# Attention-to-feed-forward transition of an eight-core transformer layer: value-bias products as fillers, output sums turned in another step, another order of two units

## The edit

1. `sum_bias`, one product at each of the steps 31 to 38, moves to the steps UNITS+3 (three products) and UNITS+5 (five), where `keep_busy` issued 6 and 10 products. Its sum goes to bank 3, and `total_bias` runs behind the loop.
2. `turn_out` of groups 0 to 2 runs as a whole at step 22 of the group, behind the first value burst of the next one, where it ran in halves at steps 20 and 21. `turn_rows` moves from 23 to 25 and `copy_rows` from 24 to 26. Group 3 keeps steps 20 and 23.
3. `finish` normalises in one operation of 128 partitions in place of four of 32; `turn_rows` is 16 products of 32 x 32 in place of four transposes; the rows of the output weights are ordered to match.
4. In the transition, PE does two of the four parts of `fc2(0, 0)` ahead of `project_out(1)`, has 8 more `keep_busy` products, and turns unit 0's rows ahead of `fc2(0, 1)`, with `values(0, 0, 1)` ahead of unit 1's turn. DVE, ACT and POOL follow that order. The Silu table is loaded at step UNITS, and POOL's residual of unit 1 waits for `ht_lo`.

```diff
--- before.py
+++ after.py
@@ -185,7 +185,7 @@
         PR = [sb(f"a_probs{kt}", [P, GP, N], F32) for kt in range(TT)]
         OT = sb("a_o_t", [P, N], F32)
         RDA = sb("a_recip_den", [P, TT, GP], F32)
-        OX = sb("a_o_rows", [ROWS, GP, TOK, DA], F32)
+        ON = sb("a_o_rows", [P, GP, TT * DA], F32)
         OCT = sb("a_o_cols", [P, N], F32)
 
 
@@ -356,7 +356,8 @@
         LATE_BATCHES = 3
         LAST_STEP = UNITS + 9
         POOL_FROM = 3
-        FILL = {UNITS + 3: 6, UNITS + 5: 10, UNITS + 7: 6}
+        BIAS = {UNITS + 3: range(0, 3), UNITS + 5: range(3, NP)}
+        FILL = {UNITS + 7: 6}
         FFN_STEP = 41
 
         def unit_at(k, stage):
@@ -367,6 +368,10 @@
 
             g, rest = divmod(k - offset, GP * TT)
             return g if rest == 0 and 0 <= g < NG else None
+
+        def after_group(k, steps):
+
+            return at_step(k, (20 if k >= UNITS else 22) + steps)
 
         def score_bank(n):
 
@@ -559,6 +564,8 @@
 
             def residual(layer, c):
                 pool.wait_ge(F.xn_ready, F.count(layer, c))
+                if (layer, c) == (0, 1):
+                    pool.wait_ge(F.ht_lo, F.count(layer, c))
                 nc.gpsimd.tensor_tensor(F.XR[c][:], F.XN[c][:], B2H[:].unsqueeze(1).broadcast_to([P, TU, P]), ALU.add)\
                     .then_inc(F.xs_ready, 1)
                 pool.wait_ge(F.xs_ready, F.count(layer, c))
@@ -636,8 +643,8 @@
             for j in range(0, NP, 2):
                 query_weights_lo(j)
             roots(0, 1)
+            root3(0, 0)
             residual(0, 1)
-            root3(0, 0)
             bias_out(0, 0)
             root3(0, 1)
             bias_out(0, 1)
@@ -789,8 +796,10 @@
                 for p in range(GP):
                     bl, hl = divmod(p, HL)
                     at = (hl * BPG + bl) * ROWS
-                    last = nc.tensor.transpose(pX[:, at:at + ROWS], OX[:, p].rearrange("r j d -> r (j d)"),
-                                               IDENT[0:ROWS, 0:ROWS])
+                    for m in range(TT):
+                        rows = slice(m * ROWS, (m + 1) * ROWS)
+                        last = nc.tensor.matmul(pX[rows, at:at + ROWS], ON[rows, p, :], IDENT[rows, rows],
+                                                start=True, stop=True)
                 last.then_inc(oc_turned, 1)
 
             def project_out(c):
@@ -799,7 +808,7 @@
                 pe.wait_ge(later_in, 16)
 
                 if c == 0:
-                    pe.wait_ge(bias_total, 1)
+                    pe.wait_ge(stacked, 2 * NG)
                 else:
                     pe.wait_ge(exp_done, UNITS)
                 for k in range(TU):
@@ -838,15 +847,16 @@
                     nc.tensor.matmul(to, W1H[:, w], F.HTL[c][:], start=False, stop=True, skip_group_check=True)\
                         .then_inc(F.fc1_done, 1)
 
-            def fc2(layer, c):
+            def fc2(layer, c, parts=range(FT)):
                 to = F.out_banks[c]
-                for t in range(FT):
+                for t in parts:
                     pe.wait_ge(F.silu_done, F.count(layer, c, FT, t + 1))
                     for k in range(TU):
 
                         last = nc.tensor.matmul(to[:, k * P:(k + 1) * P], F.Y[c][:, t, k * P:(k + 1) * P], W2[:, t, :],
                                                 start=(t == 0 and k == 0), stop=(t == FT - 1), skip_group_check=True)
-                last.then_inc(F.fc2_done, 1)
+                if FT - 1 in parts:
+                    last.then_inc(F.fc2_done, 1)
 
             def turn_xt(layer, c):
                 _, b = F.banks[c]
@@ -878,8 +888,8 @@
 
                 pe.wait_ge(bias_wide, 1)
                 pe.wait_ge(b_w_in, 48)
-                pe.wait_ge(stacked, 2 * NG)
-                nc.tensor.matmul(bank[7][:, 0:P], BVW[:, j, :], WO[:, j, :], start=(j == 0), stop=(j == NP - 1))\
+                pe.wait_ge(exp_done, UNITS)
+                nc.tensor.matmul(pS[1][:, 0:P], BVW[:, j, :], WO[:, j, :], start=(j == 0), stop=(j == NP - 1))\
                     .then_inc(bias_sum, 1)
 
             def project_b(i, qk):
@@ -1036,15 +1046,16 @@
                 for kt in range(TT):
                     if (g := at_step(k, 6 + 4 * kt)) is not None:
                         pv(g, kt)
-                for half in range(2):
-                    if (g := at_step(k, 20 + half)) is not None:
+                if (g := after_group(k, 0)) is not None:
+                    for half in range(2):
                         turn_out(g, half)
-                if (g := at_step(k, 23)) is not None:
+                if (g := after_group(k, 3)) is not None:
                     turn_rows(g)
-                if 0 <= (j := k - (FFN_STEP - 10)) < NP:
-                    sum_bias(j)
+                if k in BIAS:
+                    for j in BIAS[k]:
+                        sum_bias(j)
                 if k in FILL:
-                    keep_busy(FILL[k], pS[1])
+                    keep_busy(FILL[k], pS[0])
                 if k == FFN_STEP + 2:
                     project_out(0)
                 if k == FFN_STEP + 10:
@@ -1056,19 +1067,21 @@
                     fc1_hi(0, 0, 1)
                     fc1_lo(0, 0, 1)
 
+            fc2(0, 0, range(0, 2))
             project_out(1)
-            fc2(0, 0)
+            fc2(0, 0, range(2, FT))
+            keep_busy(8, pS[0])
             turn_h(0, 1)
-            keep_busy(8, pS[1])
+            keep_busy(8, pS[0])
             for part in range(2):
                 fc1_hi(0, 1, part)
             for part in range(2):
                 fc1_lo(0, 1, part)
+            turn_xt(0, 0)
             fc2(0, 1)
-            turn_xt(0, 0)
             values(0, 0, 0)
+            values(0, 0, 1)
             turn_xt(0, 1)
-            values(0, 0, 1)
 
             pe.wait_ge(F.xt_hi, F.count(0, 1))
             project_b(0, 0)
@@ -1291,18 +1304,20 @@
                         less(u, qk)
                 if (g := at_step(k, 18)) is not None:
                     copy_out(g)
-                if (g := at_step(k, 24)) is not None:
+                if (g := after_group(k, 4)) is not None:
                     copy_rows(g)
                 if k == FFN_STEP + 11:
                     copy_ht(0, 0)
+                if k == UNITS:
+                    load_table(ACT.Silu)
                 if k == UNITS + 3:
                     for t in range(FT):
                         silu(0, 0, t)
             copy_ht(0, 1)
             for t in range(FT):
                 silu(0, 1, t)
+            turn_hi(0, 0)
             load_table(ACT.Exp)
-            turn_hi(0, 0)
             copy_v(0, 0, 0)
             turn_hi(0, 1)
             copy_v(0, 0, 1)
@@ -1412,12 +1427,9 @@
                 nc.vector.reciprocal(RDA[:], o[:, :, 32:36]).then_inc(o_recip, 1)
                 dve.wait_ge(o_recip, g + 1)
                 wait(dve, oc_turned, g)
-                for m in range(4):
-                    part = slice(32 * m, 32 * m + 32)
-                    dst = OX[:, :, m:TOK:4, :].rearrange("r h k d -> r k h d")
-                    last = nc.vector.tensor_tensor(dst, o[part, :, 0:32].rearrange("p k (h d) -> p k h d", h=GP),
-                                                   RDA[part].unsqueeze(3).broadcast_to([32, 4, GP, DA]), ALU.mult)
-                last.then_inc(o_done, 1)
+                nc.vector.tensor_tensor(ON[:].rearrange("r h (k d) -> r k h d", d=DA),
+                                        o[:, :, 0:32].rearrange("p k (h d) -> p k h d", h=GP),
+                                        RDA[:].unsqueeze(3).broadcast_to([P, 4, GP, DA]), ALU.mult).then_inc(o_done, 1)
 
             def x_middle(c):
                 a, _ = F.banks[c]
@@ -1493,7 +1505,7 @@
             def total_bias():
                 dve.wait_ge(bias_sum, NP)
                 dve.wait_ge(wide_in, 16)
-                nc.vector.tensor_tensor(BOV[:], bank[7][:, 0:P], wide("bo"), ALU.add).then_inc(bias_total, 1)
+                nc.vector.tensor_tensor(BOV[:], pS[1][:, 0:P], wide("bo"), ALU.add).then_inc(bias_total, 1)
 
             def zero_rows(stack):
 
@@ -1612,7 +1624,7 @@
                         stack(u, qk)
                 if (g := at_step(k, -3)) is not None:
                     add_max(g)
-                if (g := at_step(k, 21)) is not None:
+                if (g := after_group(k, 1)) is not None:
                     finish(g)
                 if k == FFN_STEP + 3:
                     x_middle(0)
@@ -1623,25 +1635,24 @@
                     norm_x(0, 0)
                 if k == FFN_STEP + 12:
                     split_h(0, 0)
-                if k == FFN_STEP + 1:
-                    total_bias()
                 if k == FFN_STEP + 14:
                     zero_rows(K2)
                     pick_rows()
                 if k == UNITS + 2:
                     zero_rows(Q2)
+            total_bias()
             x_middle(1)
             unit_statistics(1, F.stats, F.stats_done)
             statistics(0, 1)
```

(8 more changed lines are left out.)

## The program it belongs to

```python
x = x + attn_a(layernorm(x))      # 16 heads of 8, rotary
x = x + ffn(layernorm(x))         # 128 -> 512 -> 128, silu, weights dequantised
x = x + attn_b(layernorm(x))      # 16 heads of 64, causal
x = x + ffn(layernorm(x))

# attn_a
attn = softmax(einsum('abhqd,abhkd->abhqk', q, k) * scale)
out = einsum('abhqk,bhkd->abhqd', attn, v)
out = swapaxes(out, 1, 2).reshape(B, N, D) @ proj_w.T + proj_b
# attn_b
z = einsum('bhst,bhta->bsha', pattern, einsum('bsd,hda->bhsa', r, Wv) + bv)
out = einsum('bsha,had->bsd', z, Wo) + bo      # bv reaches out only as the constant sum_h bv[h] @ Wo[h]
# ffn
h = (x - mu) * rsqrt(var + EPS) * gamma + beta
out = x + 0.5 * (silu(h @ w1 + b1) @ w2 + b2)
```

## The kernel as it stood

| what | us |
|---|---|
| median of 3 runs (lowest, highest) | 241.27 (240.66, 242.55) |
| the profiled execution, own time | 241.24 |
| its span, slowest core | 239.2 |
| spans of the 8 cores | 236.2 to 239.2 |
| PE busy | 219.2 (92%) |
| DVE busy | 162.3 (68%) |
| ACT busy | 144.9 (61%) |
| POOL busy | 112.4 (47%) |
| PE's share of the chain that ended last | 64% |

### Its profile

The page is one execution under the profiler, slowest core; times in us unless marked ns, Lnnn a source line. Parts: engine busy times, 40 slices in busy tenths (PEclk is TensorE's granted clock), DMA queues, the critical chain, the costliest instruction groups (busy, mean ns, idle before and its releaser), DMA issues.

```text
span 239.2 us, 4468 instructions; the slowest of 8 cores (236.2 to 239.2 us)
## 1 busy us (share of the span) xinstructions
PE 219.2 (92%) x1528; PEld 148.5 (62%) x1528; DVE 162.3 (68%) x389; ACT 144.9 (61%) x252; POOL 112.4 (47%) x188
## 2 busy tenths in 40 slices
PE   6698799899999999989689799999999999888995
PEld 6576475554646553528566566666768585655985
DVE  2697979987898675634655874858668584907561
ACT  2035332576865657666369789796877868555062
POOL 8473567999900005700530063738274554732062
PEclk9999979999999999999999999999999999999999
DMA  5999401010010000000001202354453626250001
GB/s 133 251 260 285 154 0 45 3 44 1 3 44 1 3 0 3 0 3 1 0 0 32 59 0 47 18 71 26 64 32 55 45 52 62 34 36 3 0 0 47
DMA packets 9926, 11.46 MB, mean 48 GB/s; under 512 B 1392, under 2 KB 7280, under 8 KB 9776
## 3 DMA queue, kind: packets, MB, share of 16 engines
q1 hardware_dynamic: 9904, 11.17, 24.8%
HBM read 6.32 MB, written 0.26 MB: 28 GB/s over the span
## 4 chain that ended last, share of the span: by engine, by line
PE 64%; SPq 10%; DVE 10%; ACT 6%; DMA 5%; issue 4%; POOL 0%; DVEq 0%; ACTq 0%
PE bank L761 7%; PE bank L726 6%; PE bank L770 6%; PE bank L968 6%; PE bank L920 4%; PE bank L954 4%; DMA b_q<-b_k 3%; PE bank L956 3%; PE bank L995 3%; ACT b_k L1231 3%; PE bank L847 2%; SPq L433 2%; SPq L415 2%; PE bank L937 2%; DMA a_probs<-b_recip_den 1%
## 5 line engine op out<-in xcount | busy, mean ns | idle before, releaser
L1401 DVE TENSOR_REDUCE a_neg_max<-bank 128x1 f32<-128x512 f32 x64 | 41.9, 684 | 8.6 <-PE bank L726 8.3
L1178 ACT ACTIVATE a_probs<-bank 128x512 f32<-128x512 f32 x64 | 36.3, 600 | 18.3 <-PE bank L761 17.3
L584 POOL TENSOR_SCALAR_AFFINE_SELECT a_probs<-a_probs 128x256 f32<-128x256 f32 x32 | 13.4, 419 | 47.7 <-ACT a_probs L1250 45.9
L557 POOL TENSOR_TENSOR f_rstd<-f_var,minus_half 128x2 f32<-128x2 f32 x8 | 5.5, 705 | 47.6 <-DVE f_var L1448 47.6
L954 PE MATMUL bank<-b_q,b_k 128*128 128x512 f32 (+1 forms) x64 | 22.3, 359 | 1.1 <-ACT a_probs L1250 0.6
L1520 DVE SCALAR_TENSOR_TENSOR b_k<-bank,later_consts,b_k 64x512 fp32r<-64x512 f32 x16 | 12.0, 748 | 16.1 <-ACT b_k L1231 16.0
L1231 ACT ACTIVATE b_k<-bank,later_consts 64x512 fp32r<-64x512 f32 x32 | 21.9, 684 | 0.8
L920 PE MATMUL bank<-b_k,b_q 128*128 128x256 f32 (+1 forms) x64 | 19.2, 361 | 1.2 <-ACT b_k L1231 0.3
L732 PE MATMUL bank<-a_select 128*128 128x256 f32 x126 | 20.2, 291 | 0.0
L732 PEld LDWEIGHTS bank<-a_select 128*128 128x128 f32 x126 | 18.3, 194 | 2.7 <-ACT a_select L1269 0.8
L956 PE MATMUL bank<-b_q,b_k 128*128 128x512 f32 (+1 forms) x64 | 19.6, 324 | 0.0
(11 more groups left out here) (192 smaller groups left out, 521.2 us busy)
## 6 DMA issues: line engine op xcount, KB each, us to landing
b_q<-b_q SPq DMA_DIRECT2D x8, 256.0 KB, 3.5
x_all<-in_x_all SPq DMA_DIRECT2D x3, 512.0 KB, 9.7
a_probs<-b_recip_den SPq DMA_DIRECT2D x48, 32.0 KB, 3.4
b_raw<-in_wqk_b SPq DMA_DIRECT2D x1, 1024.0 KB, 14.4
wide_consts<-in_wide SPq DMA_DIRECT2D x1, 704.0 KB, 12.6
x_all<-in_x_all SPq DMA_DIRECT2D x2, 256.0 KB, 4.4
fc_q<-in_fc_q SPq DMA_DIRECT2D x2, 256.0 KB, 12.3
b_raw<-in_wv_b SPq DMA_DIRECT2D x1, 512.0 KB, 10.2
```

Source lines behind the costliest of these rows:

```text
L1178: nc.scalar.activation(PR[kt][:, p, :], score_bank(n)[:], ACT.Exp, scale=SCALE_A).then_inc(exp_done, 1)
L1401: nc.vector.tensor_reduce(NMW[g % 2][:, qt, 32 * p:32 * p + 1], pM[n % 3][:], AX.X, ALU.max, negate=True)\
```

## Expected

The prediction took the loop of attention A to be bound by PE. The loop was to give about 2.6 us and the transition nothing: 241.3 - 2.6 = 238.7 us, 80% range 237.0 to 240.8.

## On the chip

The edit saved 1.1% of the run time.

| | before | after |
|---|---|---|
| median of 8 runs each (lowest, highest), us | 241.56 (240.66, 242.55) | 239.56 (237.79, 240.83) |
| ratio, 95% interval | | 0.9894 (0.9858, 0.9929) |
| profiled execution, us | 241.24 | 239.61 |
| its slowest core's span, us | 239.2 (core 6) | 237.0 (core 0) |
| PE / DVE / ACT busy, us | 219.2 / 162.3 / 144.9 | 218.0 / 157.4 / 144.1 |

The two medians lie 2.0 us apart. The ratio, which goes by the fast executions alone, puts the gain at 1.1%, or 2.6 of 241.6 us. The forecast was 238.7 us with a range of 237.0 to 240.8.

The account below looks back on a forecast made before the run.

Parts of the forecast that it names:

- The loop, 2.6 us forecast: Loop of attention A, bound by PE: moved bias products, a vanished wait and turns in one piece give about 2.6 us.
- Bias products, forecast 0.24 us each: Loop of attention A: eight products moved to where PE issues useless ones save 0.24 us each, 1.9 us in all.
- way to the other side: Exponentials (0.6 us each) pace burstless loop steps, halving the gain; later output projection costs net 1.3 us: 241.4 us.
- Turns in one piece behind a burst: Loop of attention A: turning the sums in one piece behind a burst is allowed 0.4 us.
- The 0.32 us wait for the split of unit 0's hidden rows: Loop: group 2's finish moves behind this split on DVE, which should take away PE's 0.32 us wait.
- The transition, forecast at nothing: Between the attentions: table load, normalisation, projection order, split and value products come to nothing either way.
- The table load ahead of the copy: Transition: the 1.28 us Silu load, with its dummy activation, holds the copy of the sums back by about 0.3 us.
- The output projection of unit 1 behind half of the second product: Transition: half the second feed-forward product, about 0.97 us, goes first; together 0.8 us later into unit 1's residual.
- The split of unit 1 without GpSimd's residual beside it: Transition: the 1.00 us split falls to 0.42 us once POOL's residual waits for it, giving 0.55 us back.
- The first rounded query: Transition: value products moved ahead of unit 1's turn let attention B's first projection start perhaps 0.3 us earlier.
- the bias products cover that time, so it brings next to nothing: Transition: the single normalisation takes some 0.8 us off 1.18, but bias products cover it, so next to no gain.

## Afterwards

### Why the forecast hit the time and missed some of its terms

The kernel went from 241.6 to 239.6 us in the medians (ratio 0.9894), and the main cause lies in the loop of attention A, which became 3.0 us shorter on the mean of eight cores (42.2 to 39.3 us from the first copy of the sums to the last exponential). Two things made that: the single normalisation together with the later place of the turns, 1.8 us, and the eight bias products that left the loop, 1.2 us. The transition gave 0.5 us. The stretches at the start and the end, which the change does not touch, came out 1.0 and 0.7 us longer in this one profiled execution, with a scatter of some 3 us between cores. These values of the parts are read from stretches of profiled executions. The launch times of the runs with one part put back are too coarse to confirm 1.2 us.

**The loop, 2.6 us forecast, 3.0 measured: near as a sum, by errors that cancelled.** Up to the last copy of the sums, which the moved table load holds back, it is 2.7 us. The bias products gave 0.7 us less than forecast, the wait for a split that was to go (0.3 us) stayed, and the turns with the single normalisation gave 1.8 us where 0.4 was allowed. That the sum came out near is luck.

- *Bias products, forecast 0.24 us each, 1.9 in all.* With them put back into the changed kernel the loop became 1.2 us longer, so they are worth 1.2 us. This is a mis-sized term. The steps that lost a product no longer take 0.69 us but 0.46, until the next product of scores comes late, by the trace just behind the end of an exponential of 0.6 us: as far as the trace can tell, ScalarE takes back a third of the gain. The forecast had this mechanism as its way to the other side, and there it put half of the loop's gain at stake; a third of one term went.
- *Turns in one piece behind a burst, allowed 0.4 us.* Here the forecast failed as an account: it gave the place a value of its own, and counted the single normalisation in the loop at nothing. Done alone on the kernel before, the new place left the loop at 44.2 us (44.0 before) and the time at 0.9993 of before, no gain at all; the single normalisation alone gave 0.3 us. Done together, with the bias products still in the loop (and the transition already in its new order), the stretch to the last exponential took 40.4 us where it had taken 42.2. In the old place the four operations of 32 partitions (1.18 us) ran on VectorE while TensorE was in a value burst, and hid there, as core 6 of the kernel before shows: the rows' turn follows without a wait.

```profile
66.93 1.07 PE L770 MATMUL bank<-a_probs,a_v_stack 128*32 128x512 f32 x8
67.24 1.18 DVE L1418 TENSOR_TENSOR a_o_rows<-bank,a_recip_den 32x128 f32<-32x128 f32 x4
68.59 0.43 PE L792 MATMUL bank<-first_consts,a_o_rows 32*128 32x32 f32 x4
```

  Two steps later they lie among steps without a burst, and TensorE waits up to 0.7 us a group for them, 1.9 us over three groups. One operation of 0.29 us is short enough for the new place. What the place itself brings, 0.4 us a group, the trace offers a reading for, which no run isolates: these are the old steps of the same core.

```profile
63.58 0.39 PE L761 MATMUL bank<-b_q,b_k 128*128 128x512 f32 x1
63.81 0.39 PE L726 MATMUL bank<-b_wqk_lo,b_q 128*128 128x512 f32 x1
...
64.83 0.45 PE L783 MATMUL bank<-first_consts,a_o_t 128*32 128x36 f32 x16
65.21 0.50 PE L726 MATMUL bank<-b_wqk_lo,b_q 128*128 128x512 f32 x1
65.55 0.40 PE L761 MATMUL bank<-b_q,b_k 128*128 128x512 f32 x1
65.88 0.45 PE L783 MATMUL bank<-first_consts,a_o_t 128*32 128x36 f32 x16
```

  Large products follow by 0.23 us, but by 0.34 and 0.33 between two halves of the turn: each half costs its 0.38 us and some 0.2 more around it. Both halves straight behind a burst took 0.57 us in the changed kernel, where the widened spacing behind the burst is there in any case (core 0):

```profile
67.68 0.64 PE L790 MATMUL bank<-first_consts,a_o_t 128*32 128x36 f32 x32
68.25 0.50 PE L733 MATMUL bank<-b_wqk_lo,b_q 128*128 128x512 f32 x1
```

- *The 0.32 us wait for the split of unit 0's hidden rows.* It was to go with the finish (reciprocal and normalisation) moved behind the split. It stayed, at 0.38 us. The split itself was the long part: 1.57 us before and 1.44 after on VectorE, while GpSimd ran the four subtractions of the query weights (5.0 and 5.2 us), against 0.43 us for the same shape where no large GpSimd operation stood beside it. The finish had stood ahead of it, but taking it away only let TensorE arrive earlier too. No run takes the subtractions away, so GpSimd's part here is a reading. Core 6 of the kernel before:

```profile
94.90 5.00 POOL L518 TENSOR_TENSOR b_wqk_lo<-b_raw,b_wqk_hi 128x512 fp32r<-128x512 f32 x4
98.60 1.57 DVE L1473 TENSOR_TENSOR f_ht_lo<-b_raw,f_ht_hi 128x256 fp32r<-128x256 f32 x1
```

**The transition, forecast at nothing, gave 0.5 us.** Its order came to next to nothing: with the old order put back, the stretch from the last exponential to the first query of attention B was 0.12 us longer. The terms were of the right kind. The table load ahead of the copy delays it by 0.24 us, where about 0.3 was forecast. The output projection of unit 1 behind half of the second product started 0.8 us later after that copy began than in the old order, as forecast. The split of unit 1 without GpSimd's residual beside it went from 0.99 to 0.43 us, 0.56 given back where 0.55 was forecast. The first rounded query came 0.5 us sooner after the copy of unit 1's turned rows had begun (2.0 to 1.5 us), where 0.3 was forecast. What the forecast had wrong is the step "the bias products cover that time, so it brings next to nothing" on the single normalisation: with the four operations back, the transition grew by 0.3 us, and the single one alone on the kernel before shortened it by 0.25. In the kernel before, TensorE had waited for the fourth operation at that place:

```profile
110.64 0.43 PE L792 MATMUL bank<-first_consts,a_o_rows 32*128 32x32 f32 x4 [0.21 <-DVE a_o_rows L1418]
```

That wait is what the single normalisation saves. The five bias products then took 1.38 us where the ten filler products took 1.46, which lets the rows' turn start another 0.08 us earlier; with the bias products back in the loop the transition was 0.07 us longer.

On the split the Trainium skill, "SBUF — State Buffer", section "Who interferes with whom", says that a VectorE instruction with two SBUF inputs contends with a GpSimd instruction that reads SBUF, through a shared read interface. The trace agrees: the split of unit 1 has two SBUF inputs, and took 0.43 us without and 0.99 us with GpSimd's residual beside it.

**The time.** 238.7 us was forecast from the 241.3 us known then; 239.6 was measured, beside 241.6 for the kernel before. The loop and the transition gave 3.5 us together, more than the 2.6 that the forecast took off, and the launch time moved by 2.0 us (medians) to 2.6 (ratio). No changed part was found behind the difference; in the profiled executions the start and end stretches, of which the forecast said nothing, were longer. That the time came out so close to the sum is in part luck.

### What to carry to other kernels

Where two engines feed each other, a shorter operation and a better place for it can be worth 0.3 us and nothing when done alone, and 1.8 us together: look under which burst the long operation hides before moving it, and shorten it first. Work taken off the busiest engine is worth its duration only until the next buffer wait: here eight products of 0.24 us gave 1.2 us. Count in each step what the second engine needs for its own part (here, by the trace, the exponential). When a reordering has four effects of some tenths with different signs, as here, undo it as a whole before believing that it helped.

### What the runs showed of the hardware that was not expected

- VectorE's multiply takes the same time for a quarter of the partitions: 32 x 128 in 0.28 us (four in 1.18), 128 x 128 in 0.29 us. Sixteen TensorE products of 32 x 32 on the array's blocks took 0.45 us in all, the four with 32 rows and all columns 0.43 us. So four times as many small products cost 0.02 us, and the price of one VectorE operation was saved three times over.
- The held-back residual moved the contention on: while GpSimd computed it later, VectorE's normalisation of unit 0 took 1.05 us for two operations. With the old order put back, and nothing running on GpSimd beside them, the two took 0.60 us (timeline of core 0, after).

```profile
115.84 1.05 DVE L1471 TENSOR_SCALAR b_raw<-x_own,f_mv,f_rstd 128x128 f32<-128x128 f32 x2
116.07 0.74 POOL L569 TENSOR_TENSOR f_xr<-f_xn,fc_bias_half 128x256 f32<-128x256 f32 x1 [0.48 <-DVE f_ht_lo L1485]
```

- A table load cost its 1.28 us and nothing behind it: the dummy activation and then the copy started 0.01 and 0.12 us after the load's end (105.57 and 105.68 against 104.28 + 1.28). The Trainium skill, "ScalarE: Activation LUTs", section "What ACT_TABLE_LOAD costs", gives about 1283 ns for the load, with which the trace agrees, and some 1380 ns of drain for a switch, of which this trace shows none behind the load; the measurement decides.
